# Moving the last token pair's output norm into the first linear-attention stage of a language-model tower

## The diff under test

The last token pair's norm is spread over pairs 0 to 2 of the first attention stage. In pair 0 only the sums and statistics of its feed-forward output remain, each behind a query subtraction; ScalarE does the normalisation that VectorE did (`tok_normed`), VectorE multiplies by the gain in pair 1 (`tok_product`) and takes the output statistics there, and the output is normalised in pair 2. The output of the token pair before it is normalised in pair 1. The reciprocal square roots of both sequences are done in one instruction of twice the width, with tensors of their own. In layer 0 the W1 split moves from ahead of pair 1 to ahead of pair 3. In later layers `ff_rstd` stands behind both prefix sums of pair 0, where it stood between them. In the token feed-forward the splits of the next input are placed earlier in VectorE's order, and the first one, with its transposes, goes into the last pair of token attention.

```diff
-POOL_STEPS = dict(ta=4, tf_0=2, tf_1=12, ...)
+POOL_STEPS = dict(ta=4, tf_0=2, tf_1=7, ...)
...
# GpSimd
+            def tok_out_rstd(stp, pair):
+                for s in range(2):
+                    pool.wait_ge(stats_ready[s], pair * 2 + (PAIRS + 2))
+                pool.tensor_tensor(out_nmean[:, :], out_mv[:, :, 0], minus_t[:, :], ALU.mult)
+                stp.done(pool.tensor_tensor(out_ve[:, :], out_mv[:, :, 1], eps_t[:, :], ALU.add))
+                stp.done(pool.tensor_tensor(out_rs[:, :], out_ve[:, :], mhalf_t[:, :], ALU.pow))
+                for s in range(2):
+                    at = slice(s * T, (s + 1) * T)
+                    pool.tensor_tensor(out_nb[:, at], out_nmean[:, at], out_rs[:, at], ALU.mult
+                                       ).then_inc(ln_rstd[s], 1)
+            def tower_rstd(stp, pair):
+                stp.done(pool.tensor_tensor(out_ve[:, :], out_rs[:, :], out_rs[:, :], ALU.mult))
+                stp.done(pool.tensor_tensor(out_var[:, :], out_ve[:, :], out_mv[:, :, 1], ALU.mult))
+                stp.done(pool.tensor_tensor(out_ve[:, :], out_var[:, :], eps_t[:, :], ALU.add))
+                for s in range(2):
+                    pool.tensor_tensor(rstd[:, tiles(pair, s)], out_ve[:, s * T:(s + 1) * T], mhalf_t[:, 0:T], ALU.pow
+                                       ).then_inc(next_rstd[s], 1)
...
+                def attention(pair, tok=None):
                     attn_front(pair)
                     front, back = steps(pair, "la_front"), steps(pair - 1, "la_back")
                     for s in range(2):
                         contexts(pair, front, s)
+                    if tok is not None:
+                        tok_out_rstd(tok, PAIRS - 1)
+                        tower_rstd(tok, PAIRS - 1)
+                        tok.close()
                     for s in range(2):
                         back_rstd(pair - 1, back, s)
...
+                pool.wait_ge(d_bo, layer * 16 + 16)
+                if first:
+                    tok = tok_steps(PAIRS - 1, "tf_1")
+                    inner_rstd(tok, 1, (PAIRS - 1) * 2 + (PAIRS + 1))
+                stp = steps(0, "la_front")
+                for s in range(2):
+                    contexts(0, stp, s)
+                stp.close()
+                if first:
+                    for s in range(2):
+                        tok_bias(PAIRS - 1, s)
+                    attn_front(0)
+                    attention(1, tok)
+                    attention(2)
+                    split_w1()
+                    attention(3)
+                else:
+                    ff_rstd(layer - 1, PAIRS - 1, 1)
+                    attn_front(0)
+                    split_w1()
+                    with pool.Fori(1, PAIRS) as pair:
+                        attention(pair)
...
# VectorE, token feed-forward
                     tok_sum(stp, pair - 1, 1)
-                    for s in range(2):
-                        tok_gain(stp, pair - 1, s)
+                    tok_gain(stp, pair - 1, 0)
                 if not last:
                     split_input(pair + 1, 0)
                 if not first:
-                    for s in range(2):
-                        tok_out_stats(stp, pair - 1, s)
-                    stp.close()
+                    tok_gain(stp, pair - 1, 1)
+                    tok_out_stats(stp, pair - 1, 0)
                 if not last:
                     split_input(pair + 1, 1)
                 if not first:
-                    for s in range(2):
-                        tok_out(pair - 1, s)
-                stp = tok_steps(pair, "tf_0")
-                tok_sum(stp, pair, 0)
-                stp.close()
+                    tok_out_stats(stp, pair - 1, 1)
+                    stp.close()
+                if not last:
+                    stp = tok_steps(pair, "tf_0")
+                    tok_sum(stp, pair, 0)
+                    stp.close()
+                    if not first:
+                        for s in range(2):
+                            tok_out(pair - 1, s)
...
# VectorE, first attention stage
                 queries(0, stp, 0)
                 if first:
-                    tok = tok_steps(PAIRS - 1, "tf_1")
+                    tok = tok_steps(PAIRS - 1, "tf_0")
+                    tok_sum(tok, PAIRS - 1, 0)
+                    tok.close()
+                    queries(0, stp, 1)
+                    tok = Steps(dve, dve_steps["tf_1"], (PAIRS - 1) * DVE_STEPS["tf_1"], 2)
                     tok_sum(tok, PAIRS - 1, 1)
-                    queries(0, stp, 1)
-                    for s in range(2):
-                        tok_gain(tok, PAIRS - 1, s)
+                    tok.close()
...
-                if first:
-                    for s in range(2):
-                        tok_out_stats(tok, PAIRS - 1, s)
-                    tok.close()
                 for s in range(2):
                     masked(0, s)
                 stp.close()
-                if first:
-                    for s in range(2):
-                        tok_out(PAIRS - 1, s)
-                with dve.Fori(1, PAIRS) as pair:
+                def tok_product(s):
+                    dve.wait_ge(h_normed[s], 1)
+                    dve.tensor_tensor(aff[s][:, :, :], aff[s][:, :, :],
+                                      rows[:, 1, :].unsqueeze(1).broadcast_to([P, T, P]), ALU.mult
+                                      ).then_inc(nrm_ready[s], 1)
+                def attention(pair, tok=None):
                     front, back = steps(pair, "la_front"), steps(pair - 1, "la_back")
+                    if tok == 1:
+                        tok_product(0)
                     attended(pair - 1, back, 0)
                     queries(pair, front, 0)
+                    if tok == 1:
+                        tok_out(PAIRS - 2, 0)
                     queries(pair, front, 1)
+                    if tok == 1:
+                        tok_product(1)
                     attended(pair - 1, back, 1)
+                    if tok == 1:
+                        tok_out(PAIRS - 2, 1)
+                    if tok == 2:
+                        tok_out(PAIRS - 1, 0)
                     attn_residual(pair - 1, back, 0, WOB)
+                    if tok == 2:
+                        tok_out(PAIRS - 1, 1)
                     masked(pair, 0)
+                    if tok == 1:
+                        out = Steps(dve, dve_steps["tf_1"], (PAIRS - 1) * DVE_STEPS["tf_1"] + 2, 2)
+                        for s in range(2):
+                            tok_out_stats(out, PAIRS - 1, s)
+                        out.close()
...
+                if first:
+                    attention(1, 1)
+                    attention(2, 2)
+                    attention(3)
+                else:
+                    with dve.Fori(1, PAIRS) as pair:
+                        attention(pair)
...
# ScalarE
+                def tok_normed(s):
+                    act.wait_ge(ln_rstd[s], (PAIRS - 1) * 2 + (PAIRS + 1))
+                    for t in range(T):
+                        ins = act.activation(aff[s][:, t, :], nrm[s][:, t, :], ACT.Identity,
+                                             scale=st_rs[s][:, t:t + 1], bias=st_nb[s][:, t:t + 1])
+                    ins.then_inc(h_normed[s], 1)
...
                 for s in range(2):
                     transposed(0, s, qT_ps, qT, qT_ready)
+                    if first and s == 0:
+                        tok_normed(0)
+                if first:
+                    tok_normed(1)
...
# VectorE, last pair of token attention
                 for s in range(2):
+                    if last:
+                        split_input(0, s)
                     dve.wait_ge(tok_p[s], pair * T + T)
...
# TensorE
-                if not last:
-                    for s in range(2):
-                        pe.wait_ge(tok_pT[s], pair * T + T)
+                for s in range(2):
+                    pe.wait_ge(tok_pT[s], pair * T + T)
+                    if last:
+                        norm_transposes(0, s, 1)
+                    else:
                         token_T(pair + 1, s)
...
             pe.wait_ge(w1_split, 1)
-            for s in range(2):
-                norm_transposes(0, s, 1)
             for u in range(ff_lead):
                 ff_up(0, u)
+            for s in range(2):
+                pe.wait_ge(tok_o_read[s], PAIRS)
             feed_forward(0, 0, first=True)
```

More of the change, by code:

```diff
@@ L30 @@
 DVE_STEPS = dict(ta=4, ta_ln=4, tf_0=2, tf_1=6, la_front=2, la_back=10, lf=2, end=1, mg=1)
-POOL_STEPS = dict(ta=4, tf_0=2, tf_1=12, la_front=10, la_back=4, lf=2, mg=4)
+POOL_STEPS = dict(ta=4, tf_0=2, tf_1=7, la_front=10, la_back=4, lf=2, mg=4)
 AT = dict(result_T=3, result=6, stats=2, gate_T=8, transposed=11, logits=12, top=15, share=18, input_T=21,
@@ L114, in build @@
         b2_twice = sb("b2_twice", [P, 1])
-        eps_t = sb("eps_t", [P, T])
-        mhalf_t = sb("mhalf_t", [P, T])
-        minus_t = sb("minus_t", [P, T])
```

(100 more changed lines are left out.)

## The computation

```python
def _L0_tok_ref(...):
    ...
    r = layer_norm(x + attn, ln_g, ln_b)
    ff = gelu(r @ w1 + b1) @ w2 + b2
    out = layer_norm(r + ff, ln_g, ln_b)
    return out

def _L0_attn_ref(x, ...):
    for i in range(DEPTH):
        h = layer_norm(x, ln1_g[i], ln1_b[i])
        q, k, v = split(h @ wq[i]), split(h @ wk[i]), split(h @ wv[i])
        x = x + (causal_linear_attn(q, k, v) @ wo[i] + bo[i])
        h = layer_norm(x, ln2_g[i], ln2_b[i])
        x = x + (gelu(h @ w1[i] + b1[i]) @ w2[i] + b2[i])
    return x

h = _L0_tok_ref(x, ...)
h = h + _L0_attn_ref(_layernorm(h), ...)
h = h + _L0_ffn_ref(_layernorm(h), ...)
```

## Where the time went without the edit

| | |
|---|---|
| median of 3 runs | 1102.91 us (1101.18 to 1103.98) |
| profiled execution: time, span | 1102.86 us, 1100.9 us |
| granted TensorE clock, mean | 0.988 |
| TensorE matmul busy | 1040.8 us (95%) |
| VectorE busy | 776.7 us (71%) |
| ScalarE busy | 742.1 us (67%) |
| GpSimd busy | 681.9 us (62%) |

### Its profile

How to read it: one execution, slowest core, us unless ns; L and a number is a source line. 1 busy time by engine, 2 the same in 40 slices (tenths; PEclk the granted TensorE clock), 3 DMA queues, 4 the chain that set the end, 5 groups by cost and what they waited for, 6 DMA issues and landing times.

```text
span 1100.9 us, 19579 instructions
## 1 busy us (share of the span) xinstructions
PE 1040.8 (95%) x5416; PEld 753.4 (68%) x5416; DVE 776.7 (71%) x2288; ACT 742.1 (67%) x1345; POOL 681.9 (62%) x1000
## 2 busy tenths in 40 slices
PE   5999988799999999899989998999999999999998
PEld 3767655686668766786668765676666767676765
DVE  2576589776557844676557732788888888888886
ACT  2555647465567555675557554788988889898886
POOL 7733367876238642776248713496868778786856
PEclk9999998799999999999999999899999999999999
DMA  4200000001000000001000000000000000000000
GB/s 132 73 1 1 1 0 20 1 0 42 0 21 1 13 29 15 5 0 41 0 20 1 1 0 1 1 10 11 10 10 10 10 13 6 19 10 10 10 11 10
DMA packets 14030, 15.58 MB, mean 14 GB/s; under 512 B 5152, under 2 KB 10144, under 8 KB 13856
## 3 DMA queue, kind: packets, MB, share of 16 engines
q1 hardware_dynamic: 12960, 12.93, 4.0%
q0 software_dynamic: 1024, 2.10, 0.7%
HBM read 12.91 MB, written 2.11 MB: 14 GB/s over the span
## 4 chain that ended last, share of the span: by engine, by line
PE 42%; issue 18%; POOL 14%; ACT 13%; DVE 12%; POOLq 1%; DVEq 0%; DMA 0%; ACTq 0%
ACT pr L1301 6%; PE ps L1443 6%; PE ps L265 5%; PE ps L1678 5%; ACT ps L1300 4%; POOL cm L480 4%; DVE hT L1031 3%; PE ps L1498 3%; POOL rstd L342 2%; PE ps L1531 2%; PE ps L1541 2%; PE ps L1515 2%; PE ps L1413 2%; PE ps L1415 2%; PE ps L1414 2%
## 5 line engine op out<-in xcount | busy, mean ns | idle before, releaser
L1300 ACT ACTIVATE ps<-ps,c_moe 128x512 f32<-128x512 f32 x256 | 168.6, 659 | 45.2 <-DVE hT L1031 44.8
L1031 DVE TENSOR_TENSOR hT<-ps,rb 128x512 f32<-128x512 f32 x256 | 174.3, 681 | 14.5 <-PE ps L1643 13.7
L1301 ACT ACTIVATE pr<-hT,c_moe 128x512 f32<-128x512 f32 x256 | 183.6, 717 | 0.0
L1443 PE MATMUL ps<-g,w_f 128*128 128x512 f32 x320 | 163.8, 593 | 0.6
L1641 PE MATMUL ps<-x_hi,w_up_hi 128*128 (+1 forms) x256 | 149.2, 583 | 3.8 <-DVE kT L1050 2.2
L480 POOL TENSOR_TENSOR cm<-cm 128x136 f32<-128x136 f32 x192 | 90.6, 472 | 49.1 <-DVE cm L889 36.6
L1176 ACT ACTIVATE g<-ps,b_all 128x512 f32<-128x512 f32 x128 | 85.9, 688 | 51.9 <-PE ps L1415 51.7
L340 POOL TENSOR_TENSOR st_nmean<-st_mv,minus_t 128x4 f32<-128x4 f32 x80 | 16.0, 200 | 165.3 <-DVE st_mv L647 165.3
L836 DVE TENSOR_TENSOR x<-ps,x 128x512 f32 (+1 forms) x64 | 44.2, 691 | 91.1 <-PE ps L265 72.1
L1413 PE MATMUL ps<-x_hi,w_hi 128*128 128x512 f32 x160 | 101.7, 636 | 1.7 <-DVE x_lo L664 1.7
L1050 DVE TENSOR_TENSOR qT<-ps,pr 128x512 f32<-128x512 f32 x128 | 88.0, 688 | 20.1 <-ACT pr L1301 18.7
(11 more groups left out here) (159 smaller groups left out, 2573.3 us busy)
## 6 DMA issues: line engine op xcount, KB each, us to landing
w_f<-ffn_w SPq DMA_DIRECT2D x5, 515.5 KB, 3.3
w_up<-moe_up SPq DMA_DIRECT2D x4, 512.0 KB, 3.9
out<-h_tok SPq DMA_DIRECT2D x8, 256.0 KB, 2.3
rb<-ratio_rows SPq DMA_DIRECT2D x7, 256.0 KB, 5.0
w_la<-attn_w SPq DMA_DIRECT2D x4, 257.0 KB, 2.7
w_dn<-moe_dn SPq DMA_DIRECT2D x4, 256.0 KB, 4.7
w_down<-moe_down SPq DMA_DIRECT2D x1, 1024.0 KB, 10.3
x<-emb,idx POOLq DMA_INDIRECT x32, 2.6
```

The source lines that it names most:

```text
L1031: dve.tensor_tensor(z2[u % 2][:, :], bank(MZB[u % 4]), rb[:, turn(b)], ALU.mult).then_inc(mz2_ready, 1)
L1300: act.activation(bank(MZB[u % 4]), bank(MZB[u % 4]), ACT.Gelu, bias=b1)
L1301: act.activation(g2[u % 2][:, :], z2[u % 2][:, :], ACT.Gelu, bias=b1).then_inc(mg_ready, 1)
L1443: ins = pe.matmul(bank(YB[s]), w_f[:, FF + j * P:FF + (j + 1) * P], g[u % 4][:, :], start=(j == 0), stop=(j == J - 1))
```

## On the chip

Change in run time: -0.39%.

The changed kernel takes 1097.77 us (median of 5 runs, 1096.80 to 1099.39) against 1102.91 us; the ratio is 0.9961, 95% interval 0.9949 to 0.9974. That is 4.3 us less by the ratio (2.9 to 5.6; the two medians lie 5.1 us apart), about half of the 9.1 us forecast. The profiled execution's span is 1094.9 us, 6.0 us shorter than before.

What follows compares the result with a forecast made beforehand. VectorE's queue, not TensorE, was taken to bound the first attention stage's start. Waits removed -10.1 us, give-back +3.0 us and token feed-forward -2.0 us sum to -9.1 us: 1093.8 us, range 1087.5 to 1100.0 us.

Steps and rivals of the forecast that it cites:

- no engine is full: Start of the first attention stage: TensorE computes 0.42 of 5 us, VectorE 4.84 us; VectorE's queue sets the order.
- The waits: TensorE's two waits for VectorE at the first attention stage's start, 5.04 and 5.09 us, would go entirely: 10.1 us less.
- The give-back: Norm work moved into the second pair costs 2.4 us on VectorE and 0.6 us on GpSimd, 3 us in all.
- six passes of 1.11 us into 4.3 us: VectorE, second pair: two products, two output normalisations and two statistics, 6.7 us, against 4.3 us free; 2.4 us given back.
- GpSimd's part of the give-back: GpSimd, second pair and later: square roots and W1 split add about 4 us against 3.6 us free; 0.6 us charged.
- its sentence on the slower side: Second pair: moved work fully exposed, GpSimd's square roots ahead of the third pair's prefix sums; about 1106.5 us, slower 0.04.
- The token feed-forward: Token feed-forward: earlier input splits shorten TensorE's 4.7 us of waits for them; 2 us of it taken as gain.
- The W1 split: Moved later on GpSimd; counted with the batched square roots as about 4 us over what GpSimd sheds elsewhere.

## Looking back

### Why the prediction was half right

The main cause of the measured outcome: taking the last token pair's norm chain out of pair 0 of the first attention stage brought that pair's query products forward by 10.3 us (201.89 to 191.62), and 6.9 us of it were lost again in pairs 1 and 2: about 3.4 us because one VectorE pass was put beside GpSimd's additions, 2.6 us because GpSimd then ran without a gap, and 0.9 us for a cause that no run shows. With the later layers' small gain that left 6.0 us in the profiled execution and 4.3 us (2.9 to 5.6) by the ratio of the runs, 0.9961. The prediction had 9.1 us. Its terms together brought 3.4 us by pair 2; the other 2.6 us of the profiled execution came from the later layers, for which its sum had no term, so as far as the prediction goes that part of the gain is luck.

- **What bounds the stage.** The prediction said that VectorE's program order, not TensorE, sets the start of the stage. Right, though its "no engine is full" does not fit the 4.84 of 5 us that it gave for VectorE: TensorE's two waits of 5.04 and 5.09 us for VectorE fell to 2.43 and 1.29 us when the norm work left VectorE's program there.
- **The waits, taken as all of 10.1 us.** Somewhat too much: 3.7 us of the two waits stay, since VectorE still has the token pair's sums and statistics, and the gains and output statistics of the pair before it, ahead of the query subtractions. TensorE's granted clock was 0.54 and 0.50 between 185 and 195 us, after these gaps, about as low as before (0.69 and 0.50). Pair 0's products still came 10.3 us earlier, with some help from the feed-forward ahead of them: with the feed-forward's order put back they came 8.0 us earlier (193.93 against 201.89), and their second half 9.4 us earlier (197.68 against 207.07).
- **The give-back, taken as 3 us.** This is the step that failed: it measured 6.9 us, and it does not hang on the feed-forward ahead, as with the feed-forward's order put back it was 6.4 us from the second half of pair 0's products to pair 2's (9.4 us won, 3.0 us left). The prediction priced VectorE's moved work by busy time against free time (six passes of 1.11 us into 4.3 us) and took a pass at its time alone. One of them, the normalisation of the third token pair's second sequence, took 4.98 us beside four GpSimd additions, against 1.10 us a few microseconds earlier with GpSimd idle. The price of 1.11 us came from a pass that ran beside GpSimd instructions of four columns; the same trace had one that took 2.06 us beside a single addition (below). The slow pass stood ahead of the residual sum and the masking, so TensorE waited 2.85 us and GpSimd's prefix sums 2.08 us. With that pass alone moved to a place where VectorE idled, the kernel took 1094.12 us, ratio 0.9933 instead of 0.9961, pair 2 began 3.3 us earlier, and the step from pair 0's products to pair 1's fell from 22.0 to 18.6 us. With two additions beside it instead of four, and VectorE's order untouched, the pass took 3.04 us. From the timeline of the kernel before:

```profile
191.10 2.06 DVE L652 TENSOR_SCALAR aff<-nrm,st_rs,st_nb 128x128 f32<-128x128 f32 x4
191.26 1.30 POOL L352 TENSOR_TENSOR h_tok<-aff,rows 128x512 f32<-128x512 f32 x1 [1.26 <-DVE aff L658]
```

- **GpSimd's part of the give-back, taken as 0.6 us.** It is about 2.5 us: from pair 1's second prefix sum at 213.71 us GpSimd never pauses for more than 0.1 us up to pair 3 (prefix sums, 5.2 us of the token pair's square roots, those of pair 0, the bias additions, the next prefix sums), and TensorE waited 2.54 us for it ahead of pair 2. The prediction compared 4 us of extra work with 3.6 us of spare time per pair, an average (which by itself gives 0.4 us and not 0.6); the order inside GpSimd's queue stood only in its sentence on the slower side. With 2.50 us of additions moved into that run, pair 2's products came 2.43 us later after the same starting point, which shows that the run sets them.
- **The token feed-forward, taken as 2 us.** TensorE's waits for the input splits fell from 4.7 to 1.0 us, with a new wait of 1.4 us for VectorE, and the stage began 3.1 us earlier (175.59 against 178.69). That was not worth 2 us in time. With the feed-forward's order alone put back, TensorE began the stage 5.2 us later than with the change and pair 2's products only 0.4 us later; the time was 1099.3 us, ratio 0.9969 (0.9957 to 0.9982), not to be told from 0.9961. Behind the feed-forward the earlier TensorE waited for VectorE (2.43 and 1.29 us) and then ran at a granted clock of 0.54 and 0.50, where with the order put back it had 1.00: of the 5.2 us 2.3 us were left at pair 0's products and 0.65 us at their second half.
- **Left out of the sum.** In layers 1 to 3 the change also puts a reciprocal square root behind the second prefix sum of pair 0. That alone, in the kernel before, made it 0.13% faster (0.04 to 0.21%), 1.4 us; in the traces each layer is about 0.7 us shorter.
- **The W1 split.** The prediction charged it to pair 1 and after as GpSimd work. Putting it back ahead of pair 1 did not slow the kernel: 1095.3 us, ratio 0.9949 (0.9929 to 0.9970). So its move two pairs later is not seen to be a part of the gain.

The page "SBUF — State Buffer" of the Trainium skill, section "Who interferes with whom", lists `tensor_scalar` among the VectorE operations that can take the SBUF port pair shared with GpSimd, where the one that starts first has the pair and the other is blocked. For GpSimd's additions the trace agrees with it: the pass took 1.10 us alone, 3.04 us beside two additions and 4.98 us beside four. The page "VectorE: DVE Perf Modes" of the Trainium skill, section "Mode 2×_2P — use both read ports for one tensor", says that an fp32 `tensor_scalar` from SBUF to SBUF reaches its double rate by using both ports; no run here shows the rate by port.

What stays open: 0.9 of the 6.9 us, by which pair 1's products still came late when the VectorE pass was moved (18.6 us after pair 0's, against 17.75 us before). A GpSimd order without its unbroken run ahead of pair 2 was not tried; with the pass moved, TensorE still waited 2.43 us there.

### What to carry to other kernels

Before moving work into the slack of a later stage, look at what runs beside it in time: on VectorE, an fp32 normalise from SBUF to SBUF next to GpSimd's elementwise additions cost 4.98 us instead of 1.10 us, and it held up all that stood behind it in the queue. Spare busy time is an average; follow the queue of the engine that will be fullest (here GpSimd) from the point where its idle time ends, since what another engine gains ahead of such a run is lost at its end, here 2.5 us, unless the run itself starts earlier. A gain at the end of one stage counts only if the next stage's first wait is for the engine that came earlier: two runs that were 5.2 us apart at the stage's first matmuls were 0.4 us apart one pair later.

### What the hardware showed that was not expected

Not every GpSimd instruction held up the VectorE pass. With the change, in pair 2, the same pass ran beside reciprocal square roots of four columns and took its usual time (timeline; start, us, engine, line):

```profile
220.21 1.98 POOL L449 TENSOR_TENSOR rstd<-out_ve,mhalf_t 128x4 f32<-128x4 f32 x2
...
220.98 1.10 DVE L668 TENSOR_SCALAR x<-h_tok,out_rs,out_nb 128x128 f32<-128x128 f32 x4
```

Two power instructions of 1.0 us cost it nothing, and two additions of 1.25 us cost it 1.94 us (3.04 against 1.10); beside GpSimd's prefix sums, about 0.5 us each, the pass took 2.02 us when it was moved to an idle place of VectorE. An estimate from these rows: while additions run, the pass gets through one of its four instructions per addition, and the others take 1.10 / 4 = 0.28 us each behind them. Two additions give 2.50 + 2 × 0.28 = 3.06 us (measured 3.04 us), four give 4.95 us (measured 4.98 us). So it was not the length of GpSimd's instruction alone that mattered. The page "SBUF — State Buffer" of the Trainium skill, section "Who interferes with whom", has the pair held for the whole instruction; for the powers this trace differs, and the measurement decides. The additions move 512 columns and the powers 4; which of their properties decides was not tried.
